# Attention cores of a vision-transformer tower: other shares of the score banks, values weighed every two key tiles

## The chip, the cores and the metric

The kernel runs on one core of a Trainium2 chip. The core has a matrix engine (TensorE, PE in the profile, with its weight loads as PEld), three engines for elementwise work and reductions (VectorE or DVE, ScalarE or ACT, GpSimd or POOL) and queues for transfers. The metric is the device time of one execution in microseconds. The kernel before takes 9179.92 us, the median of three runs (9173.72 to 9180.55).

## The reference

A tower of four layers on 8 images of 1024 tokens (1025 with the class token), 64 features each, in float32. Each layer is an attention or mixing block and a feed-forward block, with residual sums. What matters here are the three attentions that compute a softmax over the keys of 1025 tokens in the same function of the kernel:

```python
# first layer, differential attention: 8 heads of two halves, 16 score maps of width 16;
#   softmax(q k) v for each half, the second half subtracted with a factor
# third layer, relative attention: 8 heads of width 8, with a bias by relative position
attn = jnp.einsum('bnhd,bmhd->bhnm', q * scale, k)
attn = jax.nn.softmax(attn + bias[None], axis=-1)
out = jnp.einsum('bhnm,bmhd->bnhd', attn, v).reshape(Bw, Nw, Cd)
# last block: causal attention, 4 query heads and 2 key heads of width 16
scores = jnp.einsum('bhtd,bhsd->bhts', q, k) / jnp.sqrt(jnp.float32(HD))
scores = jnp.where(causal[None, None], scores, jnp.float32(-1e+30))
att = jax.nn.softmax(scores, axis=-1)
```

## The kernel before

A loop over the 8 batch elements runs the layers one after the other. The function `stacked_attention` (L496) is called three times per element: for 16 score maps (L1358), for 8 with a bias (L1860) and for 4 causal ones (L2057). Queries and keys are held as several bf16 pieces of each number stacked along the contraction, so that one bf16 matmul gives a precise score.

Tokens are padded to 9 tiles of 114, or 3 chunks of 342. Heads are taken in groups of four (G = 4), and a *stage* is one group with one chunk of 342 queries. In each stage the scores are computed twice:

- *Query-major* (L662): one unit is a tile of 114 queries against a chunk of 342 keys. DVE takes each row's maximum (L779). When a stage's 36 units are done, DVE joins and negates the maxima (L765), PE transposes them (L706), POOL splits them into three bf16 pieces (L635 to L641), and SP stores these as extra rows of the queries (L616).
- *Key-major* (L682): one unit is a tile of 114 keys against the chunk of 342 queries, with the maximum subtracted by the extra rows. ACT takes the exponential into a ring of SBUF tiles (L751), and PE weighs the values with it (`weigh`, L698): for each key tile four float32 matmuls, one for each head, into four strips of one PSUM bank.

PSUM has eight banks here: three take turns for key-major scores, three for query-major scores, one (TB = 6) is for transposes and one for the accumulated sums. A query-major unit n waits until the maximum of the unit that had its bank is taken, a key-major unit until its bank's exponential is out.

PE's order is written out by a loop over the key-major units v. `lead(v)` tells how many query-major units stand ahead of key-major unit v; in the calls with nine key tiles in every stage it is v + 68, so that 68 query-major units come first, then both kinds alternate, and at the end only key-major units are left. `ends` tells after which key tiles weighing is issued. With `keys_each` = 1 it follows each key tile, one tile behind the scores; with 2 it comes after every second one, for what is then due. Causal attention has 2 already.

```python
ends = [first[s] // G + e for s, (g, c) in enumerate(stages)
        for e in (range(1, n_keys(c) + 1) if keys_each == 1 else [*range(2, n_keys(c) - 1, 2), n_keys(c)])]
```

For nine key tiles the second form gives 2, 4, 6 and 9. The ring holds four groups of four tiles (16 of the 18 tiles passed on) in the first two calls.

Of the kernel before, what the change touches and what calls it, by code (L numbers as in the profile page):

```python
# [18 lines left out]
PT, NT = 114, 9  # L19
# [13 lines left out]
def build(nc, A, scratch, out, stop_after=LAST):  # L33
# [28 lines left out]
    with stack:  # L62
# [433 lines left out]
        def stacked_attention(nh, d, scr_q, scr_k, shared_keys, width, shared_values, causal, bias, keys_each, pair_buffers, ring_tiles, n_stores, combine):  # L496
# [15 lines left out]
            for g, c in stages:  # L512
                first.append(first[-1] + G * n_keys(c))
            NA, NV = len(units_a), len(units_b)
            assert NA == NV == first[-1]
            LATE_M, LATE_X, READY = 6, 30, 26
            ends = [first[s] // G + e for s, (g, c) in enumerate(stages)
                    for e in (range(1, n_keys(c) + 1) if keys_each == 1 else [*range(2, n_keys(c) - 1, 2), n_keys(c)])]
            R = len(ring_tiles) // G
# [47 lines left out]
            def ring(m, u):  # L567
                return ring_tiles[(m % R) * G + u]
# [8 lines left out]
            with step("scores_a", "taken", "scores_b", "raised", "summed", "max_ready", "turn_full", "turn_free",  # L577
# [65 lines left out]
                @block.tensor  # L643
                def _(pe):
                    have = set()

                    def landed(s):
                        g = stages[s][0]
                        if g not in have:
                            have.add(g)  # L650
                            pe.wait_ge(loaded[g % 2], 128 * (g // 2 + 1))

                    def query_major(n):
                        s, u, t, kc = units_a[n]
                        landed(s)
                        if n >= 3:
                            pe.wait_ge(taken, n - 2)
                        q, k, h = operands(s, u)
                        o = PS[0:PT, 3 + n % 3, :]
                        masked = causal and kc == t // 3  # L660
                        biased = bias and t < 2 and kc == 2
                        last = nc.tensor.matmul(o[:, 0:CW], q[0:rows_a, t // 3, PT * (t % 3):PT * (t % 3) + PT], chunk(k[0:rows_a], kc), start=True, stop=not (masked or biased))  # L662
                        if masked:
                            r = PT * (t % 3)
                            last = nc.tensor.matmul(o[:, r:CW], ident_bf[0:PT, 0:PT], mask_q[:, 0:CW - r], start=False, stop=True)
                        if biased:
                            k0 = RPB0 - 2 * CW
                            last = nc.tensor.matmul(o[:, k0:k0 + RPB], flip[:, :], bias_q[:, t, h, :], start=False, stop=True)
                        last.then_inc(scores_a, 1)

                    def key_major(n):
                        s, j, u = units_b[n]
                        c = stages[s][1]
                        if n == first[s]:
                            pe.wait_ge(max_stored, 16 * MAX_DMAS * (s + 1))
                        if n >= 3:
                            pe.wait_ge(raised, n - 2)
                        q, k, h = operands(s, u)
                        o = PS[0:PT, n % 3, :]
                        masked = causal and c == j // 3  # L680
                        biased = bias and j >= 7 and c == 0
                        last = nc.tensor.matmul(o[:, 0:CW], tile(k[0:rows_b], j), q[0:rows_b, c, :], start=True, stop=not (masked or biased))  # L682
                        if masked:
                            r = PT * (j % 3)
                            last = nc.tensor.matmul(o[:, 0:r + PT], ident_bf[0:PT, 0:PT], mask_k[:, CW - PT - r:CW], start=False, stop=True)
                        if biased:
                            last = nc.tensor.matmul(o[:, 0:128], flip[:, :], bias_k[:, j - 7, h, :], start=False, stop=True)
                        last.then_inc(scores_b, 1)

                    def weigh(m):  # L690
                        s, j, _ = units_b[G * m]
                        pe.wait_ge(raised, G * m + G)
                        if j == 0 and s >= 1:
                            pe.wait_ge(sums_copied, s)
                        for u in range(G):
                            h = stages[s][0] * G + u
                            v = h // 2 if shared_values else h
                            last = nc.tensor.matmul(accumulator(s, u), vv[:, j, 32 * v:32 * v + 32], ring(m, u),  # L698
                                                    start=(j == 0), stop=(j == n_keys(stages[s][1]) - 1))
                        last.then_inc(summed, 1)  # L700

                    def transpose_maxima(s, turn):
                        pe.wait_ge(max_ready, s + 1)
                        if turn:
                            pe.wait_ge(turn_free, turn)
                        nc.tensor.transpose(PS[0:3 * G, TB, 0:PT], negmax[:, s % 2, 0:3 * G], ident[0:PT, 0:PT]).then_inc(turn_full, 1)  # L706

                    def transpose_sums(s, turn):
                        pe.wait_ge(sums_copied, s + 1)
                        if turn:  # L710
                            pe.wait_ge(turn_free, turn)
                        for t in range(3):
                            last = nc.tensor.transpose(PS[0:PT, TB, 128 * t:128 * t + 128], sums[:, s % 2, PT * t:PT * t + PT], ident[:, :])
                        last.then_inc(turn_full, 1)

                    a = turn = m = 0
                    for v in range(NV + 1):
                        while a < min(NA, lead(v)) or (turn < 2 * NS and turns[turn][1] == v):
                            if turn < 2 * NS and turns[turn][1] == v and (a >= min(NA, turns[turn][0])):
                                (transpose_sums if turns[turn][2] else transpose_maxima)(turns[turn][3], turn)  # L720
                                turn += 1
                                continue
                            query_major(a)
                            a += 1
                        if v < NV:
                            key_major(v)
                        unit = (v + 1) // G
                        if v < NV and (v + 1) % G == 0 and unit - 1 in ends:
                            while m < unit - 1:
                                weigh(m)  # L730
                                m += 1
                        if v == NV - 1:
                            while m < NV // G:
                                weigh(m)
                                m += 1

                @block.scalar
                def _(act):
# [7 lines left out]
                    for n, (s, j, u) in enumerate(units_b):  # L746
                        act.wait_ge(scores_b, n + 1)
                        m = n // G
                        if m >= R and u == 0:
                            act.wait_ge(summed, m - R + 1)  # L750
                        nc.scalar.activation(ring(m, u), PS[0:PT, n % 3, 0:CW], ACT.Exp).then_inc(raised, 1)  # L751
                        if copied < NS - 1 and n + 1 == first[copied + 1] + G:
                            copy_sums(copied)
                            copied += 1
# [4 lines left out]
                def _(dve):  # L759
# [16 lines left out]
                    turn = 0  # L776
                    for n, (s, u, t, kc) in enumerate(units_a):
                        dve.wait_ge(scores_a, n + 1)
                        nc.vector.tensor_reduce(part[:, s % 2, row_of(u), t % 3, kc:kc + 1], PS[0:PT, 3 + n % 3, 0:CW], AX.X, ALU.max).then_inc(taken, 1)  # L779
                        if n + 1 == first[s + 1]:  # L780
                            negate(s)
                        while turn < 2 * NS and min(turns[turn][0] + 2, turns[min(turn + 1, 2 * NS - 1)][0]) <= n + 1:
                            take_turn(turn)
                            turn += 1
# [557 lines left out]
        def differential_attention():  # L1342
# [5 lines left out]
            def combine(dve, link, g, c, O, free):  # L1348
# [6 lines left out]
                both = weighed.rearrange("p (t i w n) -> p t i w n", t=3, i=2, w=2)  # L1355
                heads = att[:, 3 * c:3 * c + 3, 64 * g:64 * g + 64].rearrange("p t (i n) -> p t i n", i=2)
                nc.vector.tensor_tensor(heads[:, :, :, 0:31], both[:, :, :, 0, 0:31], both[:, :, :, 1, 0:31], ALU.add)
            stacked_attention(16, 16, scr_qa, scr_ka, False, 31, True, False, False, 1, buffers, wide_tiles[0:18], 12, combine)  # L1358

            with step("linked", "variance", "deviation", "product", "consumed") as (block, linked, variance, deviation, product, consumed):  # L1360

# [489 lines left out]
        def relative_attention():  # L1851
# [3 lines left out]
            def combine(dve, link, g, c, O, free):  # L1855
# [1 line left out]
                heads = sq[:, 3 * c:3 * c + 3, 32 * g:32 * g + 32].rearrange("p t (u n) -> p t u n", n=8)  # L1857
                link(nc.vector.reciprocal(rec, O[:, :, :, 8]))
                nc.vector.tensor_tensor(heads, O[:, :, :, 0:8], over(rec, 8), ALU.mult).then_inc(free[0], 1)
            stacked_attention(8, 8, scr_qb, scr_kb, False, 9, False, False, True, 1, buffers, wide_tiles[0:18], 6, combine)  # L1860
            to_features([sq], 64, [xT[0:64, :]], pad=False)
            token_products(64, lambda t: [(tile(xT, t), W["wproj"][:, :])], add_to_h)

# [318 lines left out]
```

## Time and profile before

| what | value |
|---|---|
| median of three runs | 9179.92 us |
| profiled execution | 9161.32 us, span 9159.7 us, mean granted clock 0.783 |
| PE busy | 6801.9 us, 74% of the span |
| DVE busy | 4926.8 us, 54% |
| ACT busy | 3482.2 us, 38% |
| POOL busy | 851.6 us, 9% |

Busy time is the time in which an engine has at least one instruction under way. Matmuls overlap in the records, so a duration of 0.31 or 0.35 us is the time from start to result, not the step from one matmul to the next. The granted clock is 1.00 at 2.4 GHz and 0.50 at 1.2 GHz.

### The profile page before, as it was taken

To read this page: it belongs to the slowest core of one execution; us is meant where nothing else is said; L and a number is where in the kernel's file an instruction comes from. 1 tells how busy PE (TensorE), PEld (TensorE's weight loads), DVE (VectorE), ACT (ScalarE), POOL (GpSimd) and SP (SyncE) were. 2 spreads that over 40 slices of the span, in tenths; PEclk is the share of its full clock that TensorE was granted. 3 is DMA by queue.
4 is the path that set the end of the run, shared out by engine and by line. 5 is a ranking of instruction groups with operands and counts; after the bars stand their busy time and mean duration, and the time that the engine had idled before them with its cause. 6 is when DMAs were issued, how large, how long until landed. Compare 5 with 4: busy or idle time off the path is not lost. (4 is left out here: it accounts for less than half of the span.)

```text
span 9159.7 us, 114852 instructions
## 1 busy us (share of the span) xinstructions
PE 6801.9 (74%) x38425; PEld 3549.3 (39%) x38425; DVE 4926.8 (54%) x11136; ACT 3482.2 (38%) x8147; POOL 851.6 (9%) x1257
## 2 busy tenths in 40 slices
PE   4796776868677776868669686696776868677776
PEld 2243433434334433434334343343433434334433
DVE  3574535645366544756348464474545645366544
ACT  1172423524244342534325251372423524244342
POOL 0000101010010101101010010100101010010101
PEclk9796777978688787878779686796777968688787
DMA  1200012000020001200021001200012001020001
GB/s 49 63 15 1 23 23 63 15 13 22 21 63 8 15 20 32 58 1 15 19 48 43 1 15 31 63 15 1 23 23 63 15 12 22 20 63 8 15 20 32
DMA packets 239765, 245.34 MB, mean 27 GB/s; under 512 B 75150, under 2 KB 184018, under 8 KB 238962
## 3 DMA queue, kind: packets, MB, share of 16 engines
q1 hardware_dynamic: 229906, 221.70, 10.6%
q10 hardware_dynamic: 9216, 15.77, 0.7%
q8 instruction: 318, 5.21, 0.2%
q14 instruction: 325, 2.66, 0.1%
HBM read 158.74 MB, written 77.24 MB: 26 GB/s over the span
## 5 line engine op out<-in xcount | busy, mean ns | idle before, releaser
L779 DVE TENSOR_REDUCE partmax<-PS 114x1 f32<-114x342 f32 x5760 | 2576.3, 504 | 693.3 <-PE PS L662 536.3
L751 ACT ACTIVATE P<-PS 114x342 f32<-114x342 f32 x4192 | 1612.5, 460 | 1645.8 <-PE PS L682 1220.8
L662 PE MATMUL PS<-k_pair,q_pair 96*114 96x342 bf16 (+1 forms) x1584 | 608.8, 430 | 387.1 <-PEq L50 192.3
L698 PE MATMUL PS<-P,vv 114*32 114x342 f32 x8384 | 818.3, 465 | 0.0
L751 ACT ACTIVATE gates<-PS 114x342 f32<-114x342 f32 x1424 | 547.1, 461 | 191.7 <-PE PS L682 163.4
L662 PE MATMUL PS<-FB 96*114 96x342 bf16 (+1 forms) x1584 | 533.9, 354 | 1.2
L662 PEld LDWEIGHTS PS<-k_pair,q_pair 96*114 96x114 bf16 (+1 forms) x1584 | 244.6, 156 | 711.9 <-DVE partmax L779 310.5
L877 PE MATMUL PS<-xT,gammaT 64*85 64x342 f32 (+1 forms) x1152 | 458.6, 513 | 55.1 <-POOL FB L937 49.5
L682 PE MATMUL PS<-q_pair,k_pair 99*114 99x342 bf16 (+1 forms) x1584 | 499.1, 325 | 0.0
L662 PE MATMUL PS<-tmp 96*114 96x342 bf16 (+1 forms) x1296 | 487.8, 417 | 14.4 <-DVE partmax L779 12.5
L682 PE MATMUL PS<-FB 99*114 99x342 bf16 (+1 forms) x1584 | 461.6, 323 | 8.1 <-ACT P L751 4.1
L879 PE MATMUL PS<-FB,gammaT 64*85 64x342 f32 (+1 forms) x1152 | 458.6, 513 | 0.0
L682 PE MATMUL PS<-parts 99*114 99x342 bf16 (+1 forms) x1296 | 408.4, 318 | 60.8 <-ACT P L751 44.6
L662 PE MATMUL PS<-parts 96*114 96x342 bf16 (+1 forms) x1296 | 424.8, 333 | 25.0 <-DVE partmax L779 25.0
L682 PE MATMUL PS<-tmp 99*114 99x342 bf16 (+1 forms) x1296 | 409.7, 318 | 0.0
L958 DVE TENSOR_TENSOR FA<-FA,PS 85x342 f32<-85x342 f32 x384 | 194.8, 507 | 250.4 <-ACT FA L928 238.0
L887 PE MATMUL PS<-FA,gammaT 85*64 85x342 f32 (+1 forms) x1536 | 310.4, 489 | 19.5 <-DVE FA L958 19.5
L662 PEld LDWEIGHTS PS<-FB 96*114 96x114 bf16 (+1 forms) x1584 | 216.5, 138 | 266.7 <-DVE partmax L779 246.1
L1731 ACT ACTIVATE FA<-PS 128x684 bf16<-128x684 f32 x384 | 283.7, 741 | 79.4 <-PE PS L1714 58.3
L662 PEld LDWEIGHTS PS<-tmp 96*114 96x114 bf16 (+1 forms) x1296 | 194.4, 150 | 301.8 <-DVE partmax L779 292.7
L635 POOL CAST mparts<-stat_rows 12x114 bf16<-12x114 f32 x168 | 45.3, 270 | 2861.0 <-DVE stat_rows L773 2861.0
L877 PEld LDWEIGHTS PS<-xT,gammaT 64*85 64x85 f32 (+1 forms) x1152 | 176.2, 177 | 301.9 <-DVE FA L958 83.4
(431 smaller groups left out, 10678.7 us busy)
## 6 DMA issues: line engine op xcount, KB each, us to landing
P<-scr_w SPq DMA_DIRECT2D x384, 171.0 KB, 3.2
scr_qa<-parts SPq DMA_DIRECT2D x16, 384.8 KB, 4.6
scr_ka<-P SPq DMA_DIRECT2D x16, 384.8 KB, 5.8
scr_qa<-parts SPq DMA_DIRECT2D x24, 256.5 KB, 7.5
scr_ka<-P SPq DMA_DIRECT2D x24, 256.5 KB, 7.2
q_pair<-scr_qa SPq DMA_DIRECT2D x32, 192.4 KB, 4.2
tmp<-scr_qa SPq DMA_DIRECT2D x32, 192.4 KB, 4.4
scr_qa<-parts SPq DMA_DIRECT2D x8, 769.5 KB, 9.5
```

The lines of the kernel that those rows point to most:

```text
L635: nc.gpsimd.tensor_copy(p1, rows).then_inc(pool_linked, 1)
L662: last = nc.tensor.matmul(o[:, 0:CW], q[0:rows_a, t // 3, PT * (t % 3):PT * (t % 3) + PT], chunk(k[0:rows_a], kc), start=True, stop=not (m ...
L682: last = nc.tensor.matmul(o[:, 0:CW], tile(k[0:rows_b], j), q[0:rows_b, c, :], start=True, stop=not (masked or biased))
L698: last = nc.tensor.matmul(accumulator(s, u), vv[:, j, 32 * v:32 * v + 32], ring(m, u), start=(j == 0), stop=(j == n_keys(stages[s][1]) - 1))
L751: nc.scalar.activation(ring(m, u), PS[0:PT, n % 3, 0:CW], ACT.Exp).then_inc(raised, 1)
L779: nc.vector.tensor_reduce(part[:, s % 2, row_of(u), t % 3, kc:kc + 1], PS[0:PT, 3 + n % 3, 0:CW], AX.X, ALU.max).then_inc(taken, 1)
L877: nc.tensor.matmul(PS[0:F, bank, 0:CW], w_in[0:64, e, F * j:F * j + F], chunk(xT[0:64], c), start=True, stop=True)
L879: nc.tensor.matmul(PS[0:F, bank + 1, 0:CW], w_in[64:128, e, F * j:F * j + F], x_high, start=True, stop=True).then_inc(hidden_ready, 1)
L887: last = nc.tensor.matmul(accumulator(c, j), w_out[0:F, e, j, :], hid(n, j), start=(e == 0), stop=(e == count - 1), skip_group_check=True)
L958: nc.vector.tensor_tensor(hid(n, j), hid(n, j), other, ALU.mult).then_inc(weighted, 1)
L1731: nc.scalar.activation(in_ring(sgb, n), PS[:, banks(n), 0:CW], ACT.Sign).then_inc(signed, 1)
```

## The change

In all three calls the key-major scores take turns in four PSUM banks and the query-major ones in two, where each had three. The waits of both follow: a query-major unit n now waits for the maximum of unit n - 2, a key-major unit for the exponential of unit n - 4. In the first two calls `keys_each` goes from 1 to 2; the causal call has that before and after. Nothing else is different: the same instructions in the same number, and the same `lead`.

```diff
+            VALUE_BANKS, MAX_BANKS = 4, 2
...
                     def query_major(n):
...
-                        if n >= 3:
-                            pe.wait_ge(taken, n - 2)
+                        if n >= MAX_BANKS:
+                            pe.wait_ge(taken, n - MAX_BANKS + 1)
                         q, k, h = operands(s, u)
-                        o = PS[0:PT, 3 + n % 3, :]
+                        o = PS[0:PT, VALUE_BANKS + n % MAX_BANKS, :]
...
                     def key_major(n):
...
-                        if n >= 3:
-                            pe.wait_ge(raised, n - 2)
+                        if n >= VALUE_BANKS:
+                            pe.wait_ge(raised, n - VALUE_BANKS + 1)
                         q, k, h = operands(s, u)
-                        o = PS[0:PT, n % 3, :]
+                        o = PS[0:PT, n % VALUE_BANKS, :]
...
-                        nc.scalar.activation(ring(m, u), PS[0:PT, n % 3, 0:CW], ACT.Exp).then_inc(raised, 1)
+                        nc.scalar.activation(ring(m, u), PS[0:PT, n % VALUE_BANKS, 0:CW], ACT.Exp).then_inc(raised, 1)
...
-                        nc.vector.tensor_reduce(part[:, s % 2, row_of(u), t % 3, kc:kc + 1], PS[0:PT, 3 + n % 3, 0:CW], AX.X, ALU.max).then_inc(taken, 1)
+                        nc.vector.tensor_reduce(part[:, s % 2, row_of(u), t % 3, kc:kc + 1], PS[0:PT, VALUE_BANKS + n % MAX_BANKS, 0:CW], AX.X, ALU.max).then_inc(taken, 1)
...
-            stacked_attention(16, 16, scr_qa, scr_ka, False, 31, True, False, False, 1, buffers, wide_tiles[0:18], 12, combine)
+            stacked_attention(16, 16, scr_qa, scr_ka, False, 31, True, False, False, 2, buffers, wide_tiles[0:18], 12, combine)
...
-            stacked_attention(8, 8, scr_qb, scr_kb, False, 9, False, False, True, 1, buffers, wide_tiles[0:18], 6, combine)
+            stacked_attention(8, 8, scr_qb, scr_kb, False, 9, False, False, True, 2, buffers, wide_tiles[0:18], 6, combine)
```

## Rows read from the trace of the kernel before

**Rows 1.** The page's costliest groups: line, engine, operation, count, busy us, mean ns, idle.

```profile
L779 DVE TENSOR_REDUCE partmax<-PS 114x1 f32<-114x342 f32 x5760 | 2576.3, 504 | 693.3 <-PE PS L662 536.3
L751 ACT ACTIVATE P<-PS 114x342 f32<-114x342 f32 x4192 | 1612.5, 460 | 1645.8 <-PE PS L682 1220.8
```

**Rows 2.** Waits of the whole span: who waited for whom, us, times, longest.

```profile
PEld PS L662 <- DVE partmax L779: 1151.4, 3238, 1.1
DVE partmax L779 <- PE PS L662: 536.3, 869, 17.1
...
PEld PS L682 <- ACT P L751: 247.8, 546, 0.7
```

**Rows 3.** Busy time by stretch: first element's three calls, opening, middle, end; clock after POOL.

```profile
422.50:451.40 28.90, 28.70 (x72) 11.66 (x71) 28.82 (x70) 0.03 (x1) 4.92 (x6) 0.50 0.61 136
451.40:655.10 203.70, 198.85 (x1487) 101.80 (x1485) 175.82 (x421) 144.34 (x375) 13.11 (x40) 0.99 0.07 17
655.10:686.70 31.60, 27.86 (x208) 10.62 (x208) 3.11 (x11) 25.50 (x69) 1.31 (x4) 1.00 0.01 2
947.50:978.60 31.10, 30.64 (x87) 15.17 (x86) 29.53 (x70) 0.04 (x1) 8.54 (x8) 0.50 0.12 32
978.60:1062.70 84.10, 84.00 (x647) 48.29 (x645) 69.75 (x163) 60.06 (x153) 5.24 (x16) 0.98 0.01 2
...
1303.60:1332.00 28.40, 27.43 (x100) 13.66 (x99) 28.04 (x67) 0.03 (x1) 2.62 (x8) 0.62 0.01 1
1337.70:1369.30 31.60, 30.58 (x226) 13.77 (x229) 1.64 (x6) 24.28 (x68) 1.31 (x4) 1.00 0.01 1
```

**Rows 4.** Order of time, one period of the first call's middle: start, duration, instruction, [idle].

```profile
559.87 0.35 PE L662 MATMUL PS<-k_pair,q_pair 96*114 96x342 bf16 x1
...
560.21 0.31 PE L662 MATMUL PS<-k_pair,q_pair 96*114 96x342 bf16 x1
...
560.26 1.78 DVE L779 TENSOR_REDUCE partmax<-PS 114x1 f32<-114x342 f32 x4 [0.15 <-PE PS L662]
560.36 0.31 PE L682 MATMUL PS<-FB 99*114 99x342 bf16 x1
...
560.41 1.50 ACT L751 ACTIVATE P<-PS 114x342 f32<-114x342 f32 x4 [0.60 <-PE PS L682]
...
560.83 0.13 PEld L662 LDWEIGHTS PS<-k_pair,q_pair 96*114 96x114 bf16 x1 [0.19 <-DVE partmax L779]
...
561.02 0.31 PE L682 MATMUL PS<-parts 99*114 99x342 bf16 x1
...
561.26 0.78 PE L698 MATMUL PS<-P,vv 114*32 114x342 f32 x8
...
561.97 0.35 PE L662 MATMUL PS<-k_pair,q_pair 96*114 96x342 bf16 x1
...
562.36 0.51 DVE L779 TENSOR_REDUCE partmax<-PS 114x1 f32<-114x342 f32 x1 [0.32 <-PE PS L662]
```

**Rows 5.** Order of time, end phase of the causal call, around one double burst.

```profile
1342.08 0.50 PE L682 MATMUL PS<-q_pair,k_pair 99*114 99x342 bf16 x2
...
1344.46 0.13 PEld L682 LDWEIGHTS PS<-FB 99*114 99x114 bf16 x1 [0.22 <-ACT tmp L751]
...
1344.75 1.06 PE L698 MATMUL PS<-gates,vv 114*32 114x342 f32 x10
...
1346.04 0.35 PE L682 MATMUL PS<-q_pair,k_pair 99*114 99x342 bf16 x1
```

**Rows 6.** Order of time, four units of the first call's opening at half clock.

```profile
429.71 1.76 DVE L779 TENSOR_REDUCE partmax<-PS 114x1 f32<-114x342 f32 x4
...
429.85 1.80 PE L662 MATMUL PS<-tmp 96*114 96x342 bf16 x4
```

**Rows 7.** Order of time, start of the first call's middle, still at half clock.

```profile
451.91 0.49 PE L682 MATMUL PS<-tmp 99*114 99x342 bf16 x1
...
452.48 0.49 PE L682 MATMUL PS<-tmp 99*114 99x342 bf16 x1
```

## The prediction

> **What bounds the kernel now.** I read the page's costliest groups first. The row-maximum reduction on DVE (L779) and the exponential on ACT (L751) head the list, and both belong to the attention core that the change edits [rows 1]. Second, the waits of the whole span: the weight load of a query-major score matmul (L662, called Q below) waits 1151.4 us for DVE's reduction, in 3238 waits; that of a key-major one (L682, called K) waits only 247.8 us for ACT in the P tiles, and DVE itself waits 536.3 us for Q [rows 2]. So the three maxima banks are already what Q queues for, and DVE is starved at other moments.
>
> Third, busy time by stretch. Each call of the core has three phases [rows 3]. The opening has only Q and reductions: 68 units in 28.9 us in the 16-head call (68 in 31.1 in the 8-head call, 63, by DVE's 67 instructions less four others, in 28.4 in the causal one), DVE nearly always busy, PE at half clock (0.50, 0.50, 0.62). In the middle Q and K alternate, one unit each: 432 - 68 = 364 units in 203.7 us in the 16-head call, 216 - 68 = 148 in 84.1 in the 8-head call, and 9 in the causal one, at full clock. The end has only K, exponentials and weighing, about 66 units in 31.6 us each time, at full clock. The eight batch elements repeat this.
>
> Fourth, the order of time in one period of the middle [rows 4], in us. Four units take 561.97 - 559.87 = 2.10. After the weighing burst Q, K, Q, K, Q, K go out with no wait; the fourth Q waits for the reduction of the first (weight load at 560.83, idle before it 0.19, ended by DVE; that reduction began at 560.26, lasts 0.51, so it ended at 560.77 and the release takes about 0.05). K follows 0.19 later, the burst 0.24 after that, the next Q 0.71 after the burst began, and its reduction 0.39 after the Q (0.35 for the matmul, 0.04 for the hand-over). Four reductions stand 0.42 apart (1.78 for four, 0.50 for the last); four exponentials 0.35 apart (1.50 for four, 0.46 the last). So DVE's own floor is 4 x 0.42 = 1.68 and the missing 0.42 is the burst, during which DVE runs out of filled banks.
>
> **The change part by part.** *Maxima banks, three to two.* Q(n) now waits for the reduction of n-2 instead of n-3. Behind it on PE's queue stand K(n) and any burst, so ACT waits too. The round trip from a reduction's end to the start of the one two later is release 0.05 + Q 0.35 + hand-over 0.04 = 0.44, and a reduction lasts 0.50: two units cannot take less than 0.94, or 0.47 each, against DVE's 0.42. With three banks the same 0.94 covers three units (0.31) and was hidden.
>
> *Weighing every two key tiles.* The causal call already does it: 16 weighing matmuls in one go begin at 1344.75 and the next K starts at 1346.04, so a double burst takes 1.29 where two single ones take 1.42 [rows 5]; with one pair of transitions fewer PE saves about 0.23 per 8 units (two single 0.24 + 0.71 are 1.90; one double 0.24 + 1.29, and 0.15 for the K-Q step that takes the other's place, are 1.68). But DVE now bridges a burst of 1.29 with at most two filled banks. By the planner's rule the bursts in a stage of nine key tiles weigh 2, 2, 2 and 3 tiles; a triple adds the step from single to double again: 1.29 + (1.29 - 0.71) = 1.87.
>
> *Value banks, three to four.* K(n) waits for the exponential of n-4. In the new middle K follows a Q that comes every 0.47 on average while ACT needs 0.35, so even three banks would not bind there; it is worth nothing in the middle and something in the end phase.
>
> *The middle, step by step.* Take 0 at the first Q after a burst. Reduction 1 runs 0.39 to 0.90, reduction 2 0.81 to 1.32 (its Q went out at 0.34). Q3 waits for reduction 1: 0.95, so reduction 3 runs 1.34 to 1.84. Q4 waits for reduction 2: 1.37, reduction 4 1.76 to 2.26. Then every second one is 0.94 later: Q5 1.89, Q6 2.31, Q7 2.83, Q8 3.25. K8 is 3.44, the burst begins at 3.68 and the next Q is 3.68 + 1.29 = 4.97. So 8 units take 4.97 against 4.20. A run of 12 units before a triple burst takes 4.97 + 1.88 + 0.58 = 7.43. A stage of 36 units takes 3 x 4.97 + 7.43 = 22.34 against 9 x 2.10 = 18.90: 3.44 more, 0.0956 a unit. The measured middle is 203.7/364 = 0.56 a unit and not 0.525, because of 1.3 us a stage for transposes, sums and negation; I leave this as it is. The middles have 364 + 148 = 512 units: +48.9 us per batch element.
>
> *The opening.* No K covers it. At half clock a Q takes 0.54 (1.80 for four that start 0.42 apart) [rows 6], so two units take 0.50 + 0.05 + 0.54 + 0.04 = 1.13, 0.565 each against 0.42: 68 x 0.145 = +9.9 in the 16-head and the 8-head call. In the causal call (63 units, clock 0.62, so about a quarter of them at 0.47) it is 63 x 0.12 = 7.7, and 0.8 for the mask matmuls that now lie in the round trip. Sum +28.
>
> *The end.* With three value banks four K take 1.90 by the same steps. With four: K1 to K4 go out at once, K5 waits for exponential 1 and goes at 0.90, K6 to K8 follow at 0.35; a burst 0.28 after K8 at 1.95, and the next K at 3.52; 0.44 a unit against 31.6/68 = 0.465: -2 each in the 16-head and the 8-head call. The causal end goes from 3.96 per 8 (1342.08 to 1346.04; its bursts are double already) to 3.52, -3.5. Sum -7.5.
>
> *Waits beside these.* Exponentials write into a ring of four groups; at the latest point, the group after a triple, the group needed was weighed one burst earlier, so nothing stalls. The copy of a stage's sums now waits for a triple burst, but the exponentials behind it need K that come after that burst anyway. SP and POOL keep their order.
>
> The sum per batch element is 48.9 + 28 - 7.5 = 69.4, and 8 x 69.4 = 555. The profiled execution took 9161.3 (its span is 9159.7); 9161 + 555 = 9716, and the median shown is 0.2% above the profiled one, so 9735. The unknown term is the 1.3 us a stage of other work (14.2 stages): if it hides in DVE's new idle time the result is 14.2 x 1.3 x 8 = 148 lower, if it doubles as much higher.
>
> **The rivals.** *Hidden costs (15%).* The stage work falls into the idle time (-148) and the opening's clock goes up to full, so that it loses 0.05 a unit (3.4 a call and not 9.4, -6 x 3 x 8 = -144): about 9440. For it: the causal opening has stretches at full clock. Against it: two of the three openings stand at 0.50 throughout, and nothing is added to PE there.
>
> *The clock falls (10%).* In the middle PE now waits more often. At half clock K and Q need 0.57 a unit [rows 7], so 8 units cost 4.56 + 0.2 + 2 x 1.29 = 7.3 against 4.97, +0.29 a unit; for a third of the 4096 middle units +400: about 10,130. Against it: the end phases, with K only and idle stretches of PE between, hold clock 1.00 for 31.6 us [rows 3]. The Trainium skill's "TensorE: Matmul & The Clock Gate" (A second HAM failure mode: psum-queue depth-cycling) describes just this: a matmul loop cycling through PSUM banks leaves small idle spots and its clock keeps dropping and rising. By that rule the time would be that of this rival, and the end phases here contradict it so far.
>
> *Faster (4%).* If DVE's round trip stayed hidden and PE's order alone set the time, the double burst would give its 0.23 per 8 units back: -0.029 x 512 - 7.5 = -22 per element, 9180 - 178 = 9000. It decides at one point: release, Q and hand-over must fit into 2 x 0.42 - 0.50 = 0.34; the rows have 0.44, and an additional 1.29 without refills. The same skill's "Perfetto Trace Analysis" (Matmul Optimizations) wants matmuls batched back to back, which speaks for this side.
>
> *No effect (3%)*: the banks do not set the order at all; the 3238 waits say they do.
>
> **How the numbers follow.** The forecast has 68%, its own range 9600 to 9860. Predicted 9735. The range takes in part of the cheaper rival: 9560 to 9880. A run of this kernel can tell about 0.2%: faster 4%, within it 3%, slower 93%.
>
> **What would show it.** In the profile after: reductions in pairs 0.42 and 0.52 apart, and a gap of about 1.2 us on DVE at each burst; a middle near 240 us in the 16-head call; an opening near 38; an end near 29.5; the wait of L662 for DVE well above 1151 us, that of L682 for ACT smaller. A clock below 0.95 in the middle, an opening that stays at 29, or a Q that does not wait for the reduction two before it would prove the step wrong.

## The result: 8% slower

The changed kernel takes 9913.92 us (median of four runs, 9908.09 to 9919.14) against 9179.89 (four runs, one more than were shown ahead): a ratio of 1.0801, 95% interval 1.0782 to 1.082. The forecast was slower, 9735 in a range of 9560 to 9880, so the direction held and the size did not: +734 instead of +555. The spans of the profiled executions differ by 9906.5 - 9159.7 = 746.8, and all of it lies in the three calls of the attention core (the table below adds up to 93.2 per batch element, 746 in eight).

The page of the changed kernel, two of its costliest groups (line, engine, operation, count | busy us, mean ns | idle before); the line numbers moved down by one against [rows 1]:

```profile
L780 DVE TENSOR_REDUCE partmax<-PS 114x1 f32<-114x342 f32 x5760 | 2754.5, 510 | 1309.6 <-PE PS L663 1015.8
L752 ACT ACTIVATE P<-PS 114x342 f32<-114x342 f32 x4192 | 1747.1, 463 | 1985.1 <-PE PS L683 1397.3
```

The same 5760 reductions, no shorter, and DVE's idle time ahead of them went from 693.3 to 1309.6. Its waits, who waited for whom, us, times, longest, beside [rows 2]:

```profile
PEld PS L663 <- DVE partmax L780: 1693.8, 4468, 1.6
DVE partmax L780 <- PE PS L663: 1015.8, 1020, 16.7
...
PEld PS L683 <- ACT P L752: 183.9, 631, 0.6
```

Q waits for DVE longer (1151.4 before) and DVE for Q longer too (536.3 before): two engines that take turns, each idle while the other works. K waits less for ACT.

Busy time by stretch for the first batch element, the same phases as in [rows 3] (after the stretch and its length: PE, PEld, DVE, ACT, POOL busy with counts, granted clock, DMA share, GB/s):

```profile
420.50:459.00 38.50, 32.55 (x71) 11.64 (x70) 32.20 (x70) 0.14 (x1) 4.92 (x6) 0.50 0.49 100
459.00:717.50 258.50, 235.42 (x1488) 98.72 (x1486) 186.03 (x422) 161.15 (x376) 13.10 (x40) 0.92 0.05 14
717.50:746.70 29.20, 28.38 (x207) 11.98 (x210) 3.05 (x10) 24.47 (x69) 1.31 (x4) 1.00 0.01 2
1008.80:1050.10 41.30, 34.60 (x86) 15.24 (x86) 32.30 (x70) 0.09 (x1) 8.54 (x8) 0.50 0.09 24
1050.10:1147.80 97.70, 92.44 (x648) 44.99 (x646) 72.90 (x163) 65.71 (x153) 5.24 (x16) 0.99 0.01 1
...
1385.10:1425.10 40.00, 34.88 (x100) 14.32 (x99) 31.35 (x67) 0.00 (x0) 2.62 (x8) 0.50 0.00 1
1431.30:1461.10 29.80, 29.38 (x237) 14.88 (x239) 1.67 (x7) 24.79 (x68) 1.31 (x4) 0.99 0.01 1
```

The means over the eight elements, in us; the opening runs from the first reduction of a call to its first exponential, the middle to its last reduction, the end to its last exponential:

| part | before | after | difference | predicted |
|---|---|---|---|---|
| 16-head call, opening | 28.8 | 38.4 | +9.6 | +9.9 |
| 16-head call, middle | 204.3 | 258.0 | +53.7 | +34.8 |
| 16-head call, end | 31.6 | 29.2 | -2.4 | -2 |
| 8-head call, opening | 30.9 | 41.2 | +10.3 | +9.9 |
| 8-head call, middle | 84.4 | 98.0 | +13.6 | +14.1 |
| 8-head call, end | 31.6 | 29.2 | -2.4 | -2 |
| causal call, opening | 28.6 | 40.0 | +11.4 | +8.5 |
| causal call, middle and end | 36.8 | 36.2 | -0.6 | -3.5 |

The 8-head call came out within half a microsecond in each phase. The 16-head middle did not, and its clock is 0.92 where the other stays at 0.99 (first element).

The steady middle in order of time, from one burst's refill to the next (start, duration, instruction, [idle before]), to be read beside [rows 4]:

```profile
516.21 0.52 DVE L780 TENSOR_REDUCE partmax<-PS 114x1 f32<-114x342 f32 x1 [1.20 <-PE PS L663]
...
518.33 0.13 PEld L663 LDWEIGHTS PS<-FB 96*114 96x114 bf16 x1 [0.36 <-DVE partmax L780]
...
518.75 0.13 PEld L663 LDWEIGHTS PS<-FB 96*114 96x114 bf16 x1 [0.24 <-DVE partmax L780]
...
519.28 0.13 PEld L663 LDWEIGHTS PS<-FB 96*114 96x114 bf16 x1 [0.36 <-DVE partmax L780]
...
519.72 1.36 PE L699 MATMUL PS<-P,vv 114*32 114x342 f32 x16
...
521.00 0.35 PE L663 MATMUL PS<-FB 96*114 96x342 bf16 x1
```

Each Q now waits for DVE, at steps of 0.42 and 0.53, the burst of 16 takes 1.28 to the next Q, and DVE stands idle 1.20 before the first reduction after a burst. That is the worked-out pattern.

### The profile page after: what moved, and what is told of

Its sections match the earlier page's. It is cut to its first block and busy times, and to the rows that moved or that the text cites. A ratio compares the mean times of both kernels' runs of the same rounds, so it can differ in the third digit from the quotient of the medians.

```text
span 9906.5 us, 114852 instructions
## 1 busy us (share of the span) xinstructions
PE 7269.7 (73%) x38425; PEld 3519.0 (36%) x38425; DVE 5107.9 (52%) x11136; ACT 3648.7 (37%) x8147; POOL 851.7 (9%) x1257
## 5 line engine op out<-in xcount | busy, mean ns | idle before, releaser
L780 DVE TENSOR_REDUCE partmax<-PS 114x1 f32<-114x342 f32 x5760 | 2754.5, 510 | 1309.6 <-PE PS L663 1015.8
L752 ACT ACTIVATE P<-PS 114x342 f32<-114x342 f32 x4192 | 1747.1, 463 | 1985.1 <-PE PS L683 1397.3
L663 PE MATMUL PS<-k_pair,q_pair 96*114 96x342 bf16 (+1 forms) x1584 | 683.8, 454 | 480.2 <-DMA FB<-scr_qc 167.3
L752 ACT ACTIVATE gates<-PS 114x342 f32<-114x342 f32 x1424 | 598.0, 466 | 220.0 <-PE PS L683 173.4
L663 PE MATMUL PS<-FB 96*114 96x342 bf16 (+1 forms) x1584 | 590.8, 377 | 81.4 <-DVE partmax L780 53.0
L663 PE MATMUL PS<-tmp 96*114 96x342 bf16 (+1 forms) x1296 | 532.1, 431 | 93.3 <-DVE partmax L780 84.8
L663 PE MATMUL PS<-parts 96*114 96x342 bf16 (+1 forms) x1296 | 464.8, 360 | 93.2 <-DVE partmax L780 74.1
L683 PE MATMUL PS<-FB 99*114 99x342 bf16 (+1 forms) x1584 | 491.6, 331 | 13.4 <-ACT P L752 3.2
L699 PEld LDWEIGHTS PS<-P,vv 114*32 114x32 f32 x8384 | 236.7, 115 | 330.6 <-issue 257.1
L663 PEld LDWEIGHTS PS<-parts 96*114 96x114 bf16 (+1 forms) x1296 | 170.4, 131 | 447.0 <-DVE partmax L780 353.2
```

What stands on the lines that cost most here:

```text
L752: nc.scalar.activation(ring(m, u), PS[0:PT, n % VALUE_BANKS, 0:CW], ACT.Exp).then_inc(raised, 1)
```

## The experiments

**Only the weighing** (banks as before):

```diff
-            VALUE_BANKS, MAX_BANKS = 4, 2
+            VALUE_BANKS, MAX_BANKS = 3, 3
```

> The change with its banks undone: three value banks and three maxima banks as before, values weighed every two key tiles. Theory (the maxima banks are the main cost, the longer burst a small one): by the same step-by-step working 8 units take 4.36 and a run of 12 takes 6.62, a stage 19.70 against 18.90, +0.8 in 14.2 stages; the end phase 3.96 against 3.80 per 8 units in two calls. +113 in all, about 9290, openings unchanged at 28.9 and 31.1, clock in the middle 0.98. Rival (the doubled burst is what starves DVE, whatever the banks): most of the +734 stays, 9600 or more.

Measured 9343.01, ratio 1.0185 (1.0168 to 1.0202). So 571 of the 734 go away with the banks undone, and longer bursts cost 1.9% by themselves. The 8-head middle is 86.5 in the mean (worked out 87.4), the 16-head one 223.1 and not 212.4; in the first element:

```profile
451.00:674.90 223.90, 210.68 (x1487) 103.50 (x1485) 172.39 (x421) 148.69 (x375) 13.06 (x40) 0.95 0.06 16
```

The clock is 0.95, against 0.99 before: the same part misses as in the change itself, though the banks are the old ones.

**Only the banks** (weighing after each key tile):

```diff
-            stacked_attention(16, 16, scr_qa, scr_ka, False, 31, True, False, False, 2, buffers, wide_tiles[0:18], 12, combine)
+            stacked_attention(16, 16, scr_qa, scr_ka, False, 31, True, False, False, 1, buffers, wide_tiles[0:18], 12, combine)
...
-            stacked_attention(8, 8, scr_qb, scr_kb, False, 9, False, False, True, 2, buffers, wide_tiles[0:18], 6, combine)
+            stacked_attention(8, 8, scr_qb, scr_kb, False, 9, False, False, True, 1, buffers, wide_tiles[0:18], 6, combine)
```

> The change with its weighing undone: four value banks and two maxima banks, values weighed after every key tile. Working: four units of the middle take 2.51, a stage 22.6 (+3.7); openings as in the changed kernel (+31 per element over the three calls); end phases at 0.37 a unit instead of 0.465 (-13 per element). Without a fall of the clock 9735. Theory (the clock of the 16-head middle falls because two banks leave PE idle while DVE does the four operations of the sums, and a burst then runs at half clock): the clock still falls once a stage, the 16-head middle is near 0.92 to 0.95, and the time about 9830. Rival (the fall needs the triple burst): clock 0.98, 9735.

Measured 9929.65, ratio 1.0826 (1.0808 to 1.0844): no better than the whole change, whose interval overlaps. The fall of the clock does not need the triple burst; it is deeper here (middle and end of the first 16-head call):

```profile
463.10:736.20 273.10, 248.99 (x1489) 103.17 (x1488) 188.75 (x421) 160.08 (x375) 13.03 (x40) 0.85 0.05 13
736.20:761.70 25.50, 25.07 (x208) 10.49 (x207) 3.09 (x11) 24.86 (x69) 1.30 (x4) 1.00 0.01 2
```

The mean 16-head middle is 263.9 at clock 0.90; the 8-head middle, clock 0.98, is 99.5 against 84.1 + 4.1 x 3.7 = 99.3 by the working. The end, 25.5, is what four value banks are worth with single bursts, more than with the double ones of the change (29.2). The estimate of 9830 was 100 short because the clock stayed low longer than I had put, in one stretch of the first middle for 17.1 (in the change for at most 6.8):

```profile
540.70:557.80 17.10, 17.10 (x73) 6.87 (x71) 9.92 (x21) 8.90 (x20) 1.30 (x4) 0.50 0.01 2
```

Why it does so with shorter bursts was not tested.

**The sums taken apart.** In the 16-head call DVE's operations on a stage's sums are a reciprocal, two multiplications and an addition, in one piece before the next reduction. Here the large multiplication and the addition are handed back and done one at a time after later reductions:

```diff
-                            combine(dve, link, *stages[s], PS[0:PT, TB, 0:384].rearrange("p (t u n) -> p t u n", t=3, u=G), (turn_free, n + 1))
+                            later.extend(combine(dve, link, *stages[s], PS[0:PT, TB, 0:384].rearrange("p (t u n) -> p t u n", t=3, u=G), (turn_free, n + 1)) or [])
...
+                        for _ in range(1 if n % 2 else 0):
+                            if later:
+                                later.pop(0)()
...
+                return [multiply, add]
```

> The changed kernel with one edit: in the 16-head call DVE's four operations on a stage's sums (1.3 us in one piece) are taken apart, the multiplication and the addition each come later, between two reductions. Work, banks and bursts are the same. Theory (the 1.3 us in which two banks leave PE idle bring the clock down, and the triple burst right behind runs at half clock): clock in the 16-head middle 0.97 or more, that middle near 241 instead of 258, about 9780. Rival (the stage's other work simply costs more with two banks, or the triple burst does, and the clock is only a symptom): 9880 to 9914.

Measured 9813.99, ratio 1.0705 (1.0687 to 1.0723). The same work in another order is worth 100 us. The first 16-head middle:

```profile
459.80:704.00 244.20, 223.90 (x1488) 94.93 (x1487) 182.62 (x422) 160.85 (x376) 13.07 (x40) 0.98 0.06 14
```

The mean is 245.8 at 0.97, where 241 was expected. The rival (9880 or more) is out, but pieces of DVE's work may also fit into its own waits, so this run alone doesn't part clock and stall.

**The stall filled.** Here the sums stay in one piece and the stall stays; PE only gets something to do in it. Once a stage, nine times in each middle, seven repeats of the next K matmul go into its own bank, which the real one then overwrites:

```diff
...
+                        for _ in range(7):
+                            nc.tensor.matmul(PS[0:PT, v % VALUE_BANKS, 0:CW], tile(k[0:rows_b], j), q[0:rows_b, stages[s][1], :], start=True, stop=True)
...
+                            if a in fills:
+                                idle_filler(v)
                             query_major(a)
```

> The changed kernel with one addition: in the 16-head call PE issues the next key-major matmul seven more times (into its own bank, overwritten by the real one) where it otherwise stands idle 1.24 us for DVE's four operations on the sums, once a stage. Seven times 0.15 is 1.05, so nothing comes later by it; DVE's work, banks and bursts are as in the change. Theory (that idle stretch brings the clock down): clock in the 16-head middle 0.97 or more and that middle at 241 to 246, as with the sums taken apart, about 9800. Rival (taking the sums apart helped because the pieces fit into DVE's waits; the clock is a symptom): clock about 0.92 and 9900 or more.

Measured 9808.58, ratio 1.0698 (1.068 to 1.0716): more instructions and 105 us less. For comparison first the changed kernel around one stall, in order of time:

```profile
502.86 0.22 DVE L1352 RECIPROCAL stat<-PS 114x12 f32<-114x12 f32 x1
...
503.32 0.55 DVE L1354 TENSOR_TENSOR sq<-PS,stat 114x372 f32<-114x372 f32 x1
503.90 0.35 DVE L1358 TENSOR_TENSOR att<-sq 114x186 f32<-114x186 f32 x1
504.17 3.46 DVE L780 TENSOR_REDUCE partmax<-PS 114x1 f32<-114x342 f32 x7
504.73 0.13 PEld L663 LDWEIGHTS PS<-parts 96*114 96x114 bf16 x1 [1.56 <-DVE partmax L780]
504.73 0.35 PE L663 MATMUL PS<-parts 96*114 96x342 bf16 x1 [1.24 <-DVE partmax L780]
...
507.29 1.37 PE L699 MATMUL PS<-gates,vv 114*32 114x342 f32 x8
...
510.58 0.35 PE L663 MATMUL PS<-parts 96*114 96x342 bf16 x1
...
510.97 0.51 DVE L780 TENSOR_REDUCE partmax<-PS 114x1 f32<-114x342 f32 x1 [3.34 <-PE PS L663]
```

and its clock in three stretches (the granted clock stands after the POOL count):

```profile
503.00:506.80 3.80, 2.49 (x12) 1.06 (x12) 3.65 (x10) 2.34 (x7) 0.00 (x0) 1.00 0.00 0
506.80:510.20 3.40, 3.40 (x26) 1.01 (x25) 0.73 (x2) 0.77 (x2) 0.00 (x0) 0.50 0.00 0
510.20:530.70 20.50, 18.08 (x122) 7.69 (x114) 15.63 (x37) 13.62 (x32) 1.31 (x4) 1.00 0.01 1
```

From 502.86 on DVE works on the sums; two filled banks are all that PE may go ahead, so it stands idle 1.24 until the first reduction after them is done. Shortly after, the clock is at half, 1.2 GHz, and the triple burst falls into it: from 507.29 to the next Q at 510.58 it takes 3.29 instead of 1.87, and DVE idles 3.34. The kernel with the filler, same place:

```profile
505.31 0.22 DVE L1364 RECIPROCAL stat<-PS 114x12 f32<-114x12 f32 x1
...
505.79 1.18 PE L725 MATMUL PS<-tmp 99*114 99x342 bf16 x7
...
507.18 0.35 PE L663 MATMUL PS<-parts 96*114 96x342 bf16 x1 [0.22 <-DVE partmax L792]
...
509.53 0.78 PE L699 MATMUL PS<-gates,vv 114*32 114x342 f32 x8
...
511.40 0.35 PE L663 MATMUL PS<-parts 96*114 96x342 bf16 x1
...
529.68 0.22 DVE L1364 RECIPROCAL stat<-PS 114x12 f32<-114x12 f32 x1
```

Q still comes 1.87 after the reciprocal began (504.73 - 502.86 = 507.18 - 505.31), so the stall is as long. But the triple burst now takes 511.40 - 509.53 = 1.87, and the clock of the whole middle is

```profile
461.70:707.20 245.50, 230.98 (x1551) 102.74 (x1550) 185.28 (x421) 160.55 (x375) 13.01 (x40) 0.99 0.06 14
```

The rival, which took the clock for a symptom, falls: DVE's work, the wait and the bursts are unchanged, only PE's idle time is not (0.22 where it was 1.24).

**Only the weighing, sums taken apart** (both edits above on three and three banks):

> Three value and three maxima banks, weighing every two key tiles, and the sums of the 16-head call taken apart. With the sums in one piece it took 9343, its 16-head middle 223.1 at clock 0.95, where the working gave 212.4. Theory (the same idle stretch lowers the clock there too): clock 0.98, that middle near 212, about 9255. Rival (the longer burst is dearer than worked out): clock and middle as they were, 9340.

Measured 9262.81, ratio 1.0097 (1.008 to 1.0114), the 16-head middle 213.0 in the mean; in the first element:

```profile
450.60:664.70 214.10, 205.01 (x1487) 101.61 (x1485) 171.50 (x421) 149.00 (x376) 13.09 (x40) 0.98 0.07 16
```

The clock is up from 0.95 to 0.98, so its fall had a part in the missing 10 us of the first experiment. It was not all of them: taking the sums apart also shortens PE's wait for them (one of 1.23 a stage becomes two of 0.39, 4 us an element), and without a fall of the clock it is worth 3.4 us (the last experiment). No filler was run here to part the two. That the working comes within 0.6 us is in part luck, as it left the stage work at a size that this version shortens.

**The other way** (two value and four maxima banks, single bursts):

```diff
-            VALUE_BANKS, MAX_BANKS = 4, 2
+            VALUE_BANKS, MAX_BANKS = 2, 4
```

> The kernel before with the banks moved the other way: two for values, four for maxima, weighing after every key tile. Theory (each side has a round trip; with two banks that of the exponential, 0.05 + 0.35 + 0.04 + 0.46 = 0.90 for two units, holds PE's order up in its turn): four units of the middle take 2.34 instead of 2.10, the end phases 0.56 a unit instead of 0.465, openings unchanged: about +49 per element, 9575. Rival (only DVE's maxima limit, and another bank for them is a gain): 9180 or less.

Measured 9544.06, ratio 1.0399 (1.0381 to 1.0416); the first 16-head call's middle and end:

```profile
450.40:671.80 221.40, 214.93 (x1486) 100.33 (x1484) 176.52 (x422) 151.17 (x375) 13.02 (x40) 0.97 0.06 16
671.80:711.20 39.40, 33.71 (x209) 11.48 (x209) 3.09 (x11) 27.27 (x69) 1.30 (x4) 0.91 0.01 1
```

The maxima side is not the only one that needs three banks. In the mean the 16-head middle is 218.8 (226 by the working), the 8-head one 92.3 (93), the 8-head end 37.9 (38). The 16-head end is 41.9, at a clock of 0.83 in the mean. The openings, expected unchanged, took 3.5 us an element less, 28 of the 31 us by which the expected 9575 was too high.

**Six banks at the end** (three and three, single bursts; when the last Q is out, K goes round all six):

```diff
-                        o = PS[0:PT, n % 3, :]
+                        o = PS[0:PT, value_bank(n), :]
...
+                        if LAST_V <= n < LAST_V + MAX_BANKS:
+                            pe.wait_ge(taken, max(a for a in range(NA) if a % MAX_BANKS == n - LAST_V) + 1)
+                        if value_ready(n):
+                            pe.wait_ge(raised, value_ready(n))
```

> The kernel before (three and three banks, weighing every key tile) with one edit: once the last query-major unit is out, key-major units take all six score banks in turn. Theory (the end phase is held by three banks' round trip through ACT): four units cost ACT's 4 x 0.35 = 1.40 to 1.48 instead of 1.90, ends of 31.6 become 24 to 25 in the two 9-tile calls and about 25 in the causal one, about -20 per element, 9020. Rival (the end is bound by something else, or its clock falls): 9100 to 9180.

Measured 9023.76, ratio 0.984 (0.9824 to 0.9857): 1.6% faster than before. The end phase of the first call, and its order of time from one burst to the next:

```profile
656.20:681.70 25.50, 24.86 (x208) 10.61 (x208) 3.10 (x11) 24.61 (x69) 1.31 (x4) 1.00 0.01 2
```

```profile
660.99 0.78 PE L718 MATMUL PS<-P,vv 114*32 114x342 f32 x8
...
662.09 1.50 ACT L771 ACTIVATE gates<-PS 114x342 f32<-114x342 f32 x4
...
662.42 0.78 PE L718 MATMUL PS<-P,vv 114*32 114x342 f32 x8
```

Four units take 1.43 instead of 1.90, and ACT is busy 24.61 of 25.50: it is the bound there.

**Six banks at the end and the sums taken apart:**

> As with six banks at the end, and the sums of the 16-head call taken apart as well. In the kernel before PE stands idle 0.52 us a stage for them; without it 0.5 x 10 x 8 = 40 less: about 8980. Rival (three banks hide it already): the same as with six banks alone.

Measured 8998.24, ratio 0.9817 (0.9801 to 0.9833). The 16-head middle goes from 203.5 to 200.1 in the mean, 27 us over the eight elements where 40 was expected; the two ratios' intervals overlap, so that step is shown by the trace and not by the times. It has the lowest median here.

## Why the prediction was wrong, step by step

The steps that held. The round trip of two banks: Q at steps of 0.42 and 0.53, the 8-head middle +13.6 against +14.1. The openings at 0.565 a unit: +9.6 and +10.3 against +9.9 each. Double bursts of 1.28 (worked out 1.29), with a stall of 1.20 on DVE after each. The ends of the two 9-tile calls, -2.4 against -2. That the fourth value bank is worth nothing in the middle was not tested by itself.

The step that failed is the rival I priced and put aside, *the clock falls*, at 10%, with "the end phases hold clock 1.00" as the ground against it; the sum counted every burst of the middle at full clock. I had asked whether the regular pattern would keep the clock and missed the irregular event: once a stage of the 16-head call DVE's sums take 1.31 in one piece, and PE waits for them. In the kernel before, a weighing burst falls into that wait and leaves 0.52 of it idle:

```profile
509.08 0.22 DVE L1351 RECIPROCAL stat<-PS 114x12 f32<-114x12 f32 x1
...
509.64 0.78 PE L698 MATMUL PS<-P,vv 114*32 114x342 f32 x8
...
510.95 0.35 PE L662 MATMUL PS<-parts 96*114 96x342 bf16 x1 [0.52 <-DVE partmax L779]
```

In the change no burst falls into it, and PE is idle 1.24. Either half of the change does that by itself. With only the banks changed PE stops one Q earlier, ahead of the burst, and the idle time is 1.23; with only the weighing changed no burst is due there, and with three maxima banks it is 1.24 as well:

```profile
510.91 0.22 DVE L1352 RECIPROCAL stat<-PS 114x12 f32<-114x12 f32 x1
...
512.79 0.35 PE L663 MATMUL PS<-parts 96*114 96x342 bf16 x1 [1.24 <-DVE partmax L780]
```

Counted in the traces over the eight 16-head middles, with their 72 sums:

| version | PE's longest idle time at each of the sums, us | falls of the clock to 0.50 | us at 0.50 after them |
|---|---|---|---|
| before | 0.52 | 0 | 0 |
| the change | 1.24 | 60 | 256 |
| only the banks | 1.23 | 50 | 349 |
| only the weighing | 1.23 | 37 | 126 |
| the change, sums taken apart | 0.39, twice | 17 | 58 |
| only the weighing, sums taken apart | 0.39, twice | 3 | 10 |
| the change, stall filled | 0.22 | 0 | 0 |

In the 8-head middles of the changed kernel, where the sums are two shorter operations, PE is idle 0.14 at them (median of 24), and the clock falls at none. The filler shows the price: 258.0 - 246.0 = 12.0 in the 16-head middle of each element, 96 us in all. The rival had the event and not its size: it put +400 on it.

The Trainium skill, "TensorE: Matmul & The Clock Gate" (A second HAM failure mode: psum-queue depth-cycling), tells of small idle spots at the turns of PSUM banks that make the clock fall and rise again and again. The trace agrees in that the clock of this call keeps falling and rising (0.92); but the same turns hold 0.99 in the 8-head call, and in this one once the stall is filled, so here the turns alone did not bring it down.

The other missed terms are sizes; the kernel with the filler, 9808.58, lies inside the forecast's range. *The stage work left as it was*, 1.3 us a stage: with the filler one stage lasts 529.68 - 505.31 = 24.37 at full clock, 22.34 of it the worked-out pattern, so it is 2.0. Over 10.1 stages that is 7 us an element, 57 in all, about what the idle time at the sums grew by (1.24 - 0.52 = 0.72 a stage), as the burst that covered part of it is gone. *The causal call*: its opening lost the full-clock stretch that [rows 3] show as 0.62 and stands at 0.50 throughout, +11.4 and not +8.5; its middle and end gave 0.6 and not 3.5. Its short middle, which the prediction took to be at full clock, was at 0.66 in the mean before and is at 0.50 now. Openings, causal middle and ends together miss 44 us, and the 8-head middle gives 4 back. 96 + 57 + 44 - 4 = 193 against a gap of 747 - 555 = 192.

Of the rivals, *hidden costs* pointed the wrong way (the work came more into view, not less), *faster* fell at the point named for it: 0.44 did not fit into 0.34. In the list of signs, the middle of 240 is what was refuted (258), and the clock below 0.95 was named there as proof of a wrong step.

## What to carry to other kernels

Count buffers by round trip: release, producer, hand-over and consumer, divided by the number of buffers, must stay under the consumer's own step, on both sides of a shared memory; here three and three is the balance; two banks for the values lose 4%, two for the maxima 8%. Then look at the longest thing that the consumer does between two of its regular steps, and at what the producer has to do meanwhile: here one weighing burst stood in that wait, and either edit moved it out. Cutting the long piece up gave 100 of the 734 us back. Where one phase leaves buffers of another unused, let it have them: this was the gain in this kernel.

## What the runs showed of the hardware

In the changed kernel the clock cost more than the stall that brought it down: 12.0 us in each 16-head middle, against 7 for the longer stage work. PE waited 1.24 for DVE, and what followed at 0.50 was a burst 1.42 longer. Seven matmuls a stage with no use, 1.18 us of PE time in a wait that stayed as long as it was, gave 105 us back over the kernel.

The longest wait alone does not tell whether the clock falls: one of 0.52 a stage never lowered it in the kernel before, two of 0.39 did so 17 times with the sums taken apart, and one of 1.23 or 1.24 did so 37 to 60 times in 72. With the banks alone changed the falls are fewer than in the change (50 against 60) but the clock stays at half for longer (349 us against 256), though the bursts are shorter. Both stay open.
